# A decoder layer on one core: the scan's D term on TensorE with ScalarE's copy, and the convolution's latest tap on ScalarE

## The chip, the cores and the metric

One core of a Trainium2 chip. The time is that of one execution on the device in microseconds (us), from the first to the last instruction with the launch's small rest around it; of several runs the median is told. The core has five engines with queues of their own: TensorE (PE; its weight loads are PEld), VectorE (DVE), ScalarE (ACT), GpSimd (POOL) and SyncE (SP), which starts most transfers.

## The reference, cut to what matters

The layer is a Mamba block, a cross attention and a mixture of experts, each with a residual and a layer norm. x is 4 x 512 x 256. Only the Mamba block is touched:

```python
xz = jnp.einsum('bld,ed->ble', x, in_proj_w)
xi, z = jnp.split(xz, 2, axis=-1)                       # 512 channels each
xc = conv over time, 4 taps per channel, of xi, + conv_b
xc = _silu(xc)
dt, Bm, Cm = jnp.split(einsum(xc, x_proj_w), [64, 64 + 16], axis=-1)
delta = softplus(dt @ dt_proj_w.T + dt_proj_b)
deltaA, deltaBu = exp(delta * A), delta * Bm * xc       # 16 states per channel
h = a * h + bu;  y = sum over the states of h * c       # the scan, step by step in time
y = y + xc * D
y = y * _silu(z)
out = einsum(y, out_proj_w)
```

## The kernel before, in words

Channels lie on the 128 partitions, so the 512 channels are four chunks `c`; time, 512 steps, is the free dimension; the four sequences are four batches `b`. Every engine has a program written out by hand, in which waits on counters (semaphores) set the order.

**Part 1, the projections and the convolution.** TensorE projects a chunk of `xi` into one of two PSUM banks (`inner_rows`, L671). ScalarE copies it to SBUF behind three columns of zeros (L1071), VectorE convolves it with four operations: the latest tap and the bias by a `tensor_scalar` (L1470), then three taps by `scalar_tensor_tensor`, each adding to the one before (L1475). ScalarE's SiLU gives `xc` (L1077). From `xc` TensorE makes the raw delta, B and C; ScalarE takes |v| and max(v, 0) of the delta (L1093, L1094), exp and ln; GpSimd prepares a short series (L1301, L1303), and VectorE finishes the softplus with it (L1495, L1497, L1499, L1502, L1504). This is a loop with three passes and a rest: in pass `b` the softplus of batch `b` and the convolution of batch `b + 1` are done. On ScalarE the order in a pass is: |v| and max(v, 0), the four copies, exp, ln, the SiLUs; on VectorE: the convolution, then the softplus. VectorE's L1497 waits for GpSimd's L1303, which waits for ScalarE's exp.

**Part 2, the scan.** The 16 states are taken two at a time, so a chunk is 8 units and a batch 32 units `u`. For a unit ScalarE makes exp(delta * A) in PSUM (`dA`, L1144, two units ahead), GpSimd makes delta * B * xc in SBUF (L1332, into a ring of eight), VectorE scans (L1531). TensorE spreads the two rows of C over all partitions by a matmul with a one-hot matrix (L720), and VectorE multiplies the states by it (L1573); for units 1 and 4 of each chunk (`ASIDE`) ScalarE copies C (L1136) and GpSimd multiplies (L1338) instead. TensorE adds the products of the 8 units up in the PSUM bank `ybank`, by matmuls with the identity (`add_states`, L744). Behind a chunk's last sum VectorE does `skip_rows` (L1555): gate = xc * D + ybank, into SBUF. It stands in VectorE's program behind the product of the next chunk's unit 0, that is at units 8, 16 and 24 and at unit 0 of the next batch. That operation is also what sets `ybank` free for the next chunk (`gate_st`). TensorE projects z (L730), ScalarE applies SiLU in place (L1129, with a table load on each side, since the table of exp doesn't have it), and VectorE multiplies (`gated`, L1563). Output projection and residual (L752, L1538) and the norm of batch `b - 1` are threaded into batch `b`.

TensorE does per unit: spread C of unit `u`, then add the states of unit `u - 1` (or of `u - 3` where GpSimd multiplied), then what `OUT` and `Z_AT` have at that unit. The rings and the single bank for C tie the engines together: C of unit `u` may be spread only when C of unit `u - 1` has been read.

**Part 3**, attention and experts, isn't touched.

## Time and profile before

| | us |
|---|---|
| median of 3 runs (1342.64 to 1343.33) | 1342.65 |
| profiled execution, its own time | 1340.85 |
| span of the profiled execution | 1339.0 |
| VectorE, TensorE, ScalarE, GpSimd busy in the span | 901.2, 1111.5, 684.3, 644.5 |

The span is what the profile's times count from and in; the execution's own time is 1.85 us longer. Mean granted clock of TensorE in the span is 0.933 of full speed. In the rows below a matmul in fp32 shows as two records, so that "x4" is two matmuls; an operation's duration runs to the end of its writing, and the next one of the same engine can start a little before that, so the step from start to start is shorter than the duration.

### The profile page before, as it was taken

What the parts mean: (1) busy time and instruction counts of PE and PEld (TensorE: products, weight loads), DVE (VectorE), ACT (ScalarE), POOL (GpSimd) and SP (SyncE); (2) the same over time, 40 slices, a digit from 0 to 9 for tenths busy, and PEclk for the clock granted to TensorE, in tenths of its full rate; (3) what the DMA queues carried; (4) which work ended last, traced back from release to release, by engine and by line L of the source; (5) the groups of instructions that cost most, each with busy time, mean ns of one, the idle gap of its engine ahead of it and who ended that gap; (6) DMA issues with size and microseconds to landing.
All of it is one profiled execution on the core that took longest, in us unless ns stands there. A gap on an engine that the chain in (4) does not pass through costs nothing.

```text
span 1339.0 us, 17239 instructions
## 1 busy us (share of the span) xinstructions
PE 1111.5 (83%) x5106; PEld 614.2 (46%) x5107; DVE 901.2 (67%) x1393; ACT 684.3 (51%) x1191; POOL 644.5 (48%) x398
## 2 busy tenths in 40 slices
PE   6755078888788788888999999999956999999990
PEld 2221023343333234334333434434446999999980
DVE  4888699999999999977766677766154323323225
ACT  3555446546655755642666565676522344334322
POOL 0222599899899899942324234221012333333322
PEclk9887599899899999998999999999977999999995
DMA  5100110300200110018244433420591111111115
GB/s 178 64 1 1 73 74 0 126 0 17 101 24 16 63 63 16 0 49 267 93 147 138 144 122 124 125 84 14 187 375 39 36 35 39 35 35 37 34 32 188
DMA packets 59694, 107.08 MB, mean 80 GB/s; under 512 B 11270, under 2 KB 40374, under 8 KB 57330
## 3 DMA queue, kind: packets, MB, share of 16 engines
q1 hardware_dynamic: 48474, 89.44, 19.9%
q0 software_dynamic: 8784, 14.46, 3.7%
q10 hardware_dynamic: 2384, 2.56, 0.5%
q8 instruction: 24, 0.39, 0.1%
q14 instruction: 28, 0.23, 0.1%
HBM read 84.10 MB, written 24.46 MB: 81 GB/s over the span
## 4 chain that ended last, share of the span: by engine, by line
PE 50%; issue 12%; DVE 12%; POOL 10%; DMA 2%; ACT 2%; ACTq 0%; DVEq 0%; POOLq 0%; SPq 0%
PE bank L1023 11%; PE bank L1034 10%; POOL arena L1332 8%; PE bank L840 4%; PE bank L853 4%; PE bank L828 4%; PE bank L842 3%; PE bank L744 3%; DVE arena L1531 3%; DVE arena L1573 3%; PE bank L811 2%; PE bank L795 2%; PE bank L867 1%; PE bank L921 1%; PE bank L720 1%
## 5 line engine op out<-in xcount | busy, mean ns | idle before, releaser
L1332 POOL TENSOR_TENSOR arena<-arena 128x1024 f32<-128x1024 f32 x128 | 297.5, 2357 | 3.0 <-POOL arena L1325 2.6
L1531 DVE TENSOR_TENSOR_SCAN arena<-bank,arena 128x1024 f32<-128x1024 f32 x128 | 290.5, 2276 | 9.1 <-ACT bank L1144 9.1
L744 PE MATMUL bank<-arena,cst 128*128 128x512 f32 x512 | 246.4, 615 | 0.4
L1144 ACT ACTIVATE bank<-arena 128x511 f32 (+1 forms) x256 | 165.5, 680 | 135.8 <-DVE arena L1531 135.5
L1608 DVE CUSTOM_DVE_ANT_0 arena<-bank,arena 128x512 bf16<-128x512 f32 x256 | 172.7, 688 | 87.8 <-PE bank L828 87.1
L1192 ACT ACTIVATE arena<-bank 128x512 f32<-128x512 f32 x256 | 151.7, 598 | 109.0 <-PE bank L842 105.3
L720 PE MATMUL bank<-arena,onehot 96*128 (+1 forms) x256 | 81.4, 401 | 108.0 <-DVE arena L1573 94.7
L1269 ACT ACTIVATE arena<-bank,arena 128x128 f32<-128x128 f32 x312 | 89.2, 368 | 141.0 <-PE bank L1023 141.0
L1023 PE MATMUL bank<-arena 128*128 128x128 f32 x1248 | 147.4, 277 | 0.9 <-DVE arena L1823 0.9
L744 PEld LDWEIGHTS bank<-arena,cst 128*128 128x128 f32 x512 | 100.5, 198 | 99.5 <-issue 82.9
L1023 PEld LDWEIGHTS bank<-arena 128*128 128x128 f32 x1248 | 143.9, 193 | 1.6 <-DVE arena L1823 0.9
L1034 PE MATMUL bank<-arena 128*128 x624 | 141.6, 379 | 0.0
L1829 DVE TENSOR_TENSOR arena<-bank,arena 128x256 f32<-128x256 f32 x39 | 16.6, 425 | 174.7 <-PE bank L1034 174.7
L1443 POOL DMA_INDIRECT results<-arena,place_of x39 | 41.6, 1068 | 179.5 <-DVE arena L1829 179.5
L1034 PEld LDWEIGHTS bank<-arena 128*128 128x128 f32 x624 | 115.2, 190 | 15.2
L1573 DVE TENSOR_TENSOR arena<-arena,bank 128x1024 f32<-128x1024 f32 x96 | 114.9, 1197 | 9.3 <-PE bank L720 9.3
L720 PEld LDWEIGHTS bank<-arena,onehot 96*128 96x128 bf16 x256 | 19.8, 100 | 193.6 <-DVE arena L1573 151.2
L828 PE MATMUL bank<-arena 111*128 111x512 bf16 x256 | 99.5, 391 | 5.5 <-DVE arena L1608 4.8
L840 PE MATMUL bank<-arena 111*128 111x512 bf16 x256 | 98.6, 385 | 0.9 <-ACT arena L1192 0.8
L842 PE MATMUL bank<-arena,identb 128*128 128x512 bf16 x256 | 97.6, 381 | 0.0
L1338 POOL TENSOR_TENSOR arena<-arena 128x1024 f32<-128x1024 f32 x32 | 75.4, 2355 | 30.6 <-ACT arena L1136 30.6
L853 PE MATMUL bank<-arena 128*32 128x512 f32 x512 | 68.2, 605 | 0.7 <-ACT arena L1192 0.7
(203 smaller groups left out, 1453.1 us busy)
## 6 DMA issues: line engine op xcount, KB each, us to landing
arena<-b_rows SPq DMA_DIRECT2D x16, 1024.0 KB, 4.7
arena<-in_we SPq DMA_DIRECT2D x16, 1024.0 KB, 13.3
arena<-oper SPq DMA_DIRECT2D x31, 448.0 KB, 6.7
oper<-arena SPq DMA_DIRECT2D x84, 128.0 KB, 2.0
arena<-in_mask SPq DMA_DIRECT2D x4, 1024.0 KB, 5.5
arena<-in_maskT SPq DMA_DIRECT2D x4, 1024.0 KB, 5.7
arena<-results SPq DMA_DIRECT2D x8, 512.0 KB, 6.7
arena<-inv_rows POOLq DMA_DIRECT2D x15, 256.0 KB, 5.2
```

The source lines that it names most:

```text
L744: last = nc.tensor.matmul(ybank, ident, hs[:, u % RH, j, :], start=q == 0 and j == 0, stop=q == NQ - 1 and j == QN - 1)
L828: nc.tensor.matmul(bank[m % 2][:, :], qk[0:R_END, 0, k % G, j, t * P:(t + 1) * P], qk[0:R_END, 1, k % G, j, :], start=True, stop=True).the ...
L840: nc.tensor.matmul(o, qk[0:R_END, 1, k % G, j, t * P:(t + 1) * P], qk[0:R_END, 0, k % G, j, :], start=True, stop=False)
L842: nc.tensor.matmul(o, identb[:, :], mk[:, b % 2, t, :], start=False, stop=True).then_inc(s2_mm, 1)
L1023: last = nc.tensor.matmul(o, w1c[:, s, k * FF + m * P:k * FF + (m + 1) * P], xsT[:, s, k, :], start=k == 0, stop=k == DC - 1)
L1034: last = nc.tensor.matmul(bank[4 + s][:, 0:D], hT[:, s, m, :], w2[:, bass.ds(e, 1), m, :].rearrange("p o d -> p (o d)"), start=m == 0, sto ...
L1144: last = nc.scalar.activation(dA[:, u % RA, j, 1:], delta[:, c, tok(b, L - 1, 1)], ACT.Exp, scale=A_neg[:, c, n:n + 1])
L1192: nc.scalar.activation(pe_[:, j, (TT * k + t) % 3, :], bank[2 + n % 2][:, :], ACT.Exp, scale=HD ** -0.5).then_inc(ex_done, 1)
L1332: nc.gpsimd.tensor_tensor(hs[:, u % RH], dx[:, c % 2:c % 2 + 1, :].broadcast_to([P, QN, L]), Ball[:, q * QN:(q + 1) * QN, :], ALU.mult).th ...
L1531: nc.vector.tensor_tensor_scan(h, banks[:, u % RA * QN * L:(u % RA + 1) * QN * L], h, 0.0, ALU.mult, ALU.add).then_inc(scan_done, 1)
L1573: nc.vector.tensor_tensor(hs[:, u % RH], hs[:, u % RH], Cp, ALU.mult).then_inc(hc_done, 1)
L1608: nc.vector.tensor_tensor_reduce(junk[:, m % 2, :], bank[m % 2][:, :], mq[:, k // G % 2, t, :], -1.0, 3e38, ALU.add, ALU.min, negm[:, k % ...
```

## The change

The D term becomes a matmul. GpSimd makes, ahead of the scan, a 128 x 128 diagonal matrix of D for each chunk (`diag_d`), and TensorE begins each chunk's sum in `ybank` with `diag_d` times `xc`; the states are added to it. The finished sum is copied to `gate` by ScalarE (`keep_y`), at unit 2 of the next chunk, behind the exponentials of that unit; VectorE's `skip_rows` is gone.

The convolution's first operation becomes an activation: ScalarE reads the bank a second time, with the tap as scale and the bias as bias, into `conv`; VectorE keeps three operations, and waits for `xi_out`, which now comes behind the second reading.

```diff
--- before.py
+++ after.py
@@ -227,6 +227,7 @@
         zs = place([IC, L])
         gate = place([2, L])
         xtok = place([TT, D])
+        diag_d = place([IC, P])
         assert at[0] <= TOP_AT
 
         CS_AT, CS_STEP = DI * 2, DC * 2 * DI + IC * (RK + 3 * ROWS) - DI * 2
@@ -704,7 +705,7 @@
             dt_project(B - 1)
 
 
-            pe.wait_ge(set0, 3)
+            pe.wait_ge(set0, 3 + IC)
             pe.wait_ge(parts_done, SEED + B)
             pe.wait_ge(dt_out, SEED + IC * B)
 
@@ -736,13 +737,14 @@
                 c, q = u // NQ, u % NQ
                 if q == 0:
                     pe.wait_ge(gate_st, SEED + IC * b + c)
+                    nc.tensor.matmul(ybank, diag_d[:, c, :], xc[:, c, tok(b)], start=True, stop=False)
                 if u in ASIDE:
                     pe.wait_ge(hp_done, SEED + len(ASIDE) * b + ASIDE.index(u) + 1)
                 else:
                     pe.wait_ge(hc_done, SEED + (UNITS - len(ASIDE)) * b + on_dve(u) + 1)
                 for j in range(QN):
                     last = nc.tensor.matmul(ybank, ident, hs[:, u % RH, j, :],
-                                            start=q == 0 and j == 0, stop=q == NQ - 1 and j == QN - 1)
+                                            start=False, stop=q == NQ - 1 and j == QN - 1)
                 last.then_inc(y_done, 1)
 
             def out_project(b, t):
@@ -1068,7 +1070,9 @@
                 for c in range(IC):
                     act.wait_ge(xi_mm, SEED + IC * b + c + 1)
                     act.wait_ge(conv_done, SEED + IC * (b - 1) + c + 1)
-                    nc.scalar.activation(xi[:, c, TAPS - 1:], bank[c % 2][:, :], ACT.Copy).then_inc(xi_out, 1)
+                    nc.scalar.activation(xi[:, c, TAPS - 1:], bank[c % 2][:, :], ACT.Copy)
+                    nc.scalar.activation(conv[:, c, :], bank[c % 2][:, :], ACT.Identity, bias=conv_b[:, c:c + 1],
+                                         scale=conv_w[:, c, TAPS - 1:TAPS]).then_inc(xi_out, 1)
 
             def convolved(b):
                 for c in range(IC):
@@ -1135,6 +1139,11 @@
                     act.wait_ge(hp_done, SEED + len(ASIDE) * b + i)
                     nc.scalar.activation(cs, Cp, ACT.Copy).then_inc(cs_done, 1)
 
+                def keep_y(b, c):
+                    act.wait_ge(y_done, SEED + UNITS * b + NQ * (c + 1))
+                    act.wait_ge(gate_done, SEED + IC * b + c - 1)
+                    nc.scalar.activation(gate[:, c % 2, :], ybank, ACT.Copy).then_inc(gate_st, 1)
+
                 for u in range(UNITS):
                     c, q = u // NQ, u % NQ
                     act.wait_ge(scan_done, SEED + UNITS * b + u - RA + 1)
@@ -1144,6 +1153,10 @@
                         last = nc.scalar.activation(dA[:, u % RA, j, 1:], delta[:, c, tok(b, L - 1, 1)], ACT.Exp,
                                                     scale=A_neg[:, c, n:n + 1])
                     last.then_inc(da_done, 1)
+                    if u >= NQ + 2 and u % NQ == 2:
+                        keep_y(b, u // NQ - 1)
+                    if u == 2 and not first_batch:
+                        keep_y(b - 1, IC - 1)
                     if u - 2 in ASIDE:
                         keep_c(u - 2)
                     if u in SILU_AT:
@@ -1154,6 +1167,9 @@
             batch(0, True)
             with act.Fori(1, B) as b:
                 batch(b, False)
+            act.wait_ge(y_done, SEED + UNITS * B)
+            act.wait_ge(gate_done, SEED + IC * B - 2)
+            nc.scalar.activation(gate[:, (IC - 1) % 2, :], ybank, ACT.Copy).then_inc(gate_st, 1)
 
             def keep_x1(i):
                 act.wait_ge(xt_mm, i + 1)
@@ -1315,6 +1331,8 @@
                 nc.gpsimd.tensor_tensor(shift[:, :], shift[:, :], rs[:, :], ALU.mult).then_inc(shift_done, 1)
 
             pool.wait_ge(delta_done, SEED + B)
+            for c in range(IC):
+                nc.gpsimd.tensor_scalar(diag_d[:, c, :], ident, D_skip[:, c:c + 1], 1.0, ALU.mult, ALU.mult).then_inc(set0, 1)
 
             def batch(b, first_batch):
                 for u in range(UNITS):
@@ -1465,13 +1483,10 @@
             def convolve(b):
                 for c in range(IC):
                     dve.wait_ge(xi_out, SEED + IC * b + c + 1)
-                    dve.wait_ge(xc_done, SEED + IC * (b - 1) + c + 1)
-                    w = TAPS - 1
-                    nc.vector.tensor_scalar(conv[:, c, :], xi[:, c, w:w + L], conv_w[:, c, w:w + 1],
-                                            conv_b[:, c:c + 1], ALU.mult, ALU.add).then_inc(conv_st, 1)
                     for k in range(1, TAPS):
                         w = TAPS - 1 - k
-                        dve.wait_ge(conv_st, SEED + (TAPS - 1) * (IC * b + c) + k)
+                        if k > 1:
+                            dve.wait_ge(conv_st, SEED + (TAPS - 2) * (IC * b + c) + k - 1)
                         nc.vector.scalar_tensor_tensor(
                             conv[:, c, :], xi[:, c, w:w + L], conv_w[:, c, w:w + 1], conv[:, c, :], ALU.mult,
                             ALU.add).then_inc(conv_done if k == TAPS - 1 else conv_st, 1)
@@ -1549,12 +1564,6 @@
                 for t in range(TT):
                     nc.vector.bn_aggr(mv[:, t, :], stats[:, t, :]).then_inc(mv_done, 1)
 
-            def skip_rows(b, c):
-                dve.wait_ge(y_done, SEED + UNITS * b + NQ * (c + 1))
-                dve.wait_ge(gate_done, SEED + IC * b + c - 1)
-                nc.vector.scalar_tensor_tensor(gate[:, c % 2, :], xc[:, c, tok(b)], D_skip[:, c:c + 1],
-                                               ybank, ALU.mult, ALU.add).then_inc(gate_st, 1)
-
             def gated(b, c):
                 dve.wait_ge(gate_st, SEED + IC * b + c + 1)
                 dve.wait_ge(zs_done, SEED + IC * b + c + 1)
@@ -1571,12 +1580,8 @@
                         dve.wait_ge(scan_done, SEED + UNITS * b + u + 1)
                         dve.wait_ge(c_mm, SEED + UNITS * b + u + 1)
                         nc.vector.tensor_tensor(hs[:, u % RH], hs[:, u % RH], Cp, ALU.mult).then_inc(hc_done, 1)
-                    if u and u % NQ == 0:
-                        skip_rows(b, u // NQ - 1)
                     if u in GATE_AT:
                         gated(b, GATE_AT.index(u))
-                    if not first_batch and u == 0:
-                        skip_rows(b - 1, IC - 1)
                     if not first_batch and u == 1:
                         gated(b - 1, IC - 1)
                     if not first_batch and u - 1 in OUT:
@@ -1589,7 +1594,6 @@
             batch(0, True)
             with dve.Fori(1, B) as b:
                 batch(b, False)
-            skip_rows(B - 1, IC - 1)
             gated(B - 1, IC - 1)
 
             def parts_of(b, i, o):
```

On ScalarE, at the third chunk boundary of the first batch (units 26 and 27: L1144, now L1153, are the exponentials, L1129, now L1133, the SiLU of z with its table load), before:

```order
L1144 ACTIVATE bank<-arena 128x511 [waits scan_done]
L1144 ACTIVATE bank<-arena 128x511
L1129 ACT_TABLE_LOAD
L1129 ACTIVATE bank<-bank 128x512 [waits z_mm]
L1144 ACT_TABLE_LOAD [waits scan_done]
L1144 ACTIVATE bank<-arena 128x511 x2
```

and with the change:

```order
L1153 ACTIVATE bank<-arena 128x511 [waits scan_done]
L1153 ACTIVATE bank<-arena 128x511
L1145 ACTIVATE arena<-bank 128x512 [waits gate_done,y_done]
L1133 ACT_TABLE_LOAD
L1133 ACTIVATE bank<-bank 128x512 [waits z_mm]
L1153 ACT_TABLE_LOAD [waits scan_done]
L1153 ACTIVATE bank<-arena 128x511 x2
```

The copy of the sum (L1145), with its wait for TensorE's last sum, now stands ahead of the SiLU's table load.

On TensorE, at a chunk boundary of the first batch (L720, now L721, spreads C; L744, now L746, adds states), before:

```order
L720 MATMUL bank<-arena,onehot 128x512 [waits hc_done]
L720 MATMUL bank<-arena,onehot 128x512
L744 MATMUL bank<-arena,cst 128x512 [waits hc_done,gate_st]
L744 MATMUL bank<-arena,cst 128x512
L720 MATMUL bank<-arena,onehot 128x512 [waits cs_done]
```

and with the change:

```order
L721 MATMUL bank<-arena,onehot 128x512 [waits hc_done]
L721 MATMUL bank<-arena,onehot 128x512
L740 MATMUL bank<-arena 128x512 [waits gate_st]
L746 MATMUL bank<-arena,cst 128x512 [waits hc_done]
L746 MATMUL bank<-arena,cst 128x512
L721 MATMUL bank<-arena,onehot 128x512 [waits cs_done]
```

The D term (L740) takes over the wait for the free bank, and stands ahead of the next spreading of C.

On VectorE, one chunk of the convolution in the loop of part 1, before:

```order
L1468 REGISTER_ALU [waits xi_out]
L1470 TENSOR_SCALAR arena<-arena 128x512 [waits xc_done]
L1474 ISA
L1475 SCALAR_TENSOR_TENSOR arena<-arena 128x512 [waits conv_st]
L1474 REGISTER_ALU
L1475 SCALAR_TENSOR_TENSOR arena<-arena 128x512 [waits conv_st]
L1474 REGISTER_ALU
L1475 SCALAR_TENSOR_TENSOR arena<-arena 128x512 [waits conv_st]
```

and with the change:

```order
L1490 SCALAR_TENSOR_TENSOR arena<-arena 128x512 [waits xi_out]
L1489 ISA
L1490 SCALAR_TENSOR_TENSOR arena<-arena 128x512 [waits conv_st]
L1489 REGISTER_ALU
L1490 SCALAR_TENSOR_TENSOR arena<-arena 128x512 [waits conv_st]
```

Four operations with three waits for one another become three with two; the wait for ScalarE is now on the first of the three.

## Rows read from the trace of the kernel before

**Rows 1.** Stretches of the whole run: us, busy us (xinstructions) by engine, clock, DMA share, GB/s
```profile
0.00:156.00 156.00, 86.08 (x162) 29.76 (x163) 115.49 (x109) 76.31 (x100) 28.55 (x16) 0.82 0.16 53
...
374.00:483.00 109.00, 89.80 (x242) 38.85 (x241) 105.27 (x76) 63.83 (x89) 99.67 (x49) 0.97 0.12 43
```

**Rows 2.** Instructions of one line: count, duration ns min/median/max, first and last start us
```profile
L1555 DVE SCALAR_TENSOR_TENSOR arena<-arena,bank x16: 731/740/748, 191.0 to 595.5; 128x512 f32<-128x512 f32 x16
...
L1470 DVE TENSOR_SCALAR arena<-arena x16: 540/542/2121, 12.5 to 111.1; 128x512 f32<-128x512 f32 x16
...
L1475 DVE SCALAR_TENSOR_TENSOR arena<-arena x48: 750/752/4882, 13.0 to 114.7; 128x512 f32<-128x512 f32 x48
...
L1093 ACT ACTIVATE arena<-bank,arena x16: 685/697/722, 30.6 to 133.9; 128x512 f32<-128x512 f32 x16
```

**Rows 3.** Timeline, all engines, third chunk boundary of batch 2: start us, us, instructions [idle before]
```profile
457.59 1.28 ACT L1129 ACT_TABLE_LOAD   x1
457.75 1.88 PE L744 MATMUL bank<-arena,cst 128*128 128x512 f32 x4
...
459.47 1.88 PE L730 MATMUL bank<-xx,arena 128*128 x4
...
460.48 0.74 DVE L1555 SCALAR_TENSOR_TENSOR arena<-arena,bank 128x512 f32<-128x512 f32 x1
...
461.14 2.28 DVE L1531 TENSOR_TENSOR_SCAN arena<-bank,arena 128x1024 f32<-128x1024 f32 x1
...
461.39 0.58 ACT L1129 ACTIVATE bank<-bank 128x512 f32<-128x512 f32 x1 [2.52 <-PE bank L730]
...
464.61 2.29 DVE L1531 TENSOR_TENSOR_SCAN arena<-bank,arena 128x1024 f32<-128x1024 f32 x1 [1.19 <-ACT bank L1144]
```

**Rows 4.** The same timeline, TensorE behind that boundary
```profile
461.62 1.88 PE L744 MATMUL bank<-arena,cst 128*128 128x512 f32 x4
...
465.58 0.60 PE L720 MATMUL bank<-arena,onehot 96*128 x2 [2.07 <-ACT arena L1136]
...
468.07 1.04 PE L720 MATMUL bank<-arena,onehot 96*128 x2 [1.89 <-DVE arena L1573]
```

**Rows 5.** Stretch behind that pause, columns as in rows 1
```profile
468.00:474.00 6.00, 5.93 (x9) 2.46 (x10) 6.00 (x5) 2.23 (x4) 6.00 (x3) 0.50 0.44 147
```

**Rows 6.** Timeline, VectorE's wait for TensorE late in batches 0, 1 and 2
```profile
260.16 1.22 DVE L1573 TENSOR_TENSOR arena<-arena,bank 128x1024 f32<-128x1024 f32 x1 [0.63 <-PE bank L720]
...
368.82 1.22 DVE L1573 TENSOR_TENSOR arena<-arena,bank 128x1024 f32<-128x1024 f32 x1 [1.17 <-PE bank L720]
...
477.76 1.22 DVE L1573 TENSOR_TENSOR arena<-arena,bank 128x1024 f32<-128x1024 f32 x1 [1.46 <-PE bank L720]
```

**Rows 7.** Timeline, second pass of the loop ahead of the scan, three engines
```profile
72.85 0.60 ACT L1071 ACTIVATE arena<-bank 128x512 f32<-128x512 f32 x1 [1.12 <-PE bank L671]
...
79.60 4.55 POOL L1303 TENSOR_TENSOR arena<-arena 128x2048 f32<-128x2048 f32 x1
...
79.83 6.45 DVE L1475 SCALAR_TENSOR_TENSOR arena<-arena 128x512 f32<-128x512 f32 x3
...
87.33 2.28 DVE L1497 SCALAR_TENSOR_TENSOR arena<-arena 128x2048 f32<-128x2048 f32 x1
```

**Rows 8.** Timeline, first pass of that loop
```profile
40.19 0.60 ACT L1071 ACTIVATE arena<-bank 128x512 f32<-128x512 f32 x1 [1.12 <-PE bank L671]
...
46.76 4.82 POOL L1303 TENSOR_TENSOR arena<-arena 128x2048 f32<-128x2048 f32 x1
...
53.97 2.29 DVE L1497 SCALAR_TENSOR_TENSOR arena<-arena 128x2048 f32<-128x2048 f32 x1
```

**Rows 9.** Timeline, third pass of that loop
```profile
114.25 4.82 POOL L1303 TENSOR_TENSOR arena<-arena 128x2048 f32<-128x2048 f32 x1
...
120.68 2.28 DVE L1497 SCALAR_TENSOR_TENSOR arena<-arena 128x2048 f32<-128x2048 f32 x1
```

**Rows 10.** Timeline, GpSimd, the one operation on a 128x128 tile
```profile
13.82 0.29 POOL L1295 CAST identb<-cst 128x128 bf16<-128x128 f32 x1
```

## The prediction

> **What bounds the kernel now.** I read the stretches first. The change touches two of the three parts of the run: the projections and convolutions (0 to 156 us) and the scan (156 to 597 us). In the first part VectorE is busy 115.5 of 156 us and TensorE's granted clock averages 0.82; in one batch of the scan, batch 2, VectorE is busy 105.27 of 109.0 us, GpSimd 99.67, TensorE 89.80, ScalarE 63.83 [rows 1]. So VectorE is nearly full in the scan, GpSimd close behind, and ScalarE has room for 45 us. What is left on VectorE, 3.7 us per batch, is waits at a few places, and the reader should look at two of them. At the third chunk boundary VectorE waits 1.19 us for ScalarE's exponentials, which stand behind a SiLU that waits for TensorE [rows 3]. Some 13 us later it waits for TensorE, which then runs at half clock [rows 5, 6].
>
> Then the lines. The D term is one VectorE operation of 740 ns, 16 times (L1555). The convolution's first operation is 542 ns, 16 times (L1470), and three of 752 ns follow it, one of which has taken 4,882 ns (L1475) [rows 2]. Last, the timeline of the first part shows why: the long one lasts until GpSimd's own long operation is over [rows 7].
>
> **The change, part by part.**
>
> Scan, VectorE. The D term's operation holds VectorE 0.66 us, from 460.48 to the start of the scan behind it at 461.14 [rows 3]. 15 of the 16 lie inside the loops, one at each chunk boundary; the 16th is at the very end. Where VectorE is working back to back, all that follows moves up by 0.66. At the third boundary of each batch it can't: the scan at 464.61 starts when ScalarE's exponential allows it, so 0.66 less on VectorE is 0.66 more of waiting. That leaves 15 - 4 = 11 boundaries, 11 x 0.66 = 7.3 us gained.
>
> Scan, ScalarE. It gets 16 copies of 0.60 us (a copy of the same shape takes that [rows 7]), each behind a wait for the sum of the chunk. The next exponentials and the copy of C stand behind that wait. At three boundaries of four the exponentials are issued two units ahead, so I cost this at nothing; if that cover went, rival 4 has the price. At the third the copy comes before the SiLU. TensorE's last sum ends at 457.75 + 1.88 = 459.63, the copy at 460.23, and the table load, which now hides behind the wait for TensorE, at 461.51, where the SiLU starts at 461.39 today [rows 3]. That costs 0.12 us four times, 0.5 us.
>
> Scan, TensorE. 16 matmuls more. Two of this size take 1.88 us [rows 4], so 0.94 each, 15 us in all, on an engine with 19 us to spare per batch. In a batch they delay the sums and, since the engine works in order, the broadcast of the next C. VectorE reads that broadcast only behind the following scan of 2.28 us, so a delay of 0.94 is hidden unless the broadcast is already late. In return the new matmul waits for ScalarE's copy where the sum waited for VectorE. I take nothing; the other end is a broadcast that is late at one boundary of each batch, 4 x 0.94 = 3.8 us, which alone would give 1339.2 and stays in the range. The last chunk's copy on ScalarE (0.60) takes the place of VectorE's 0.74 on the way out of the scan: nothing.
>
> GpSimd makes four 128 x 128 diagonals between the last delta and the first product of the scan, and VectorE's first scan waits for that product, so this lies on the path. The nearest row is a cast of that tile, 0.29 us [rows 10]: 4 x 0.29 = 1.2 us lost. None of the rows has a per-partition scalar on GpSimd; I keep double, 2.3 us, for the range, and nothing as the other end.
>
> The clock. Behind the third boundary TensorE stops at 463.50 and, but for one 0.60 us broadcast, does nothing until 468.07 [rows 4]; then it runs at 0.50, its lower level of 1.2 GHz, for 6 us [rows 5]. VectorE's waits for it late in batches 0, 1 and 2 are 0.63 + 1.17 + 1.46 = 3.3 us [rows 6]. The new matmul, 0.94, falls into this pause and shortens 4.57 us to about 3.6. No row tells whether that keeps the clock up. The ends are nothing and 3.3 us gained; I take the share by which the pause shrinks, a fifth, 0.7 us.
>
> Part before the scan. VectorE loses 4 x 0.54 = 2.2 us per batch, and ScalarE reads the bank twice: a biased read is 697 ns [rows 2] and back to back it adds some 0.6. This loop doesn't simply wait for VectorE. ScalarE's exponential starts only after its last copy, GpSimd's product after the exponential, and VectorE's next long step (L1497) after that product. In the second pass the product ends at 79.60 + 4.55 = 84.15. The convolution, stuck meanwhile, ends only at 86.28, and L1497 starts 1.05 us later at 87.33, after the comparison ahead of it [rows 7]. Without 2.2 us the convolution is over before GpSimd begins, and L1497 follows the product by 1.05. But the product comes later. In this pass and the third, TensorE's third chunk waits for the first bank to be read, so ScalarE's second readings delay the last copy by two times 0.6; in the first pass TensorE is ahead, and it is once. So:
> - first pass: 46.76 + 4.82 + 0.6 + 1.05 = 53.23 for 53.97, 0.7 gained [rows 8];
> - second pass: 84.15 + 1.2 + 1.05 = 86.40 for 87.33, 0.9 gained [rows 7];
> - third pass: 114.25 + 4.82 + 1.2 + 1.05 = 121.32 for 120.68, 0.6 lost [rows 9].
>
> Together 1.0 us gained. The first convolution, ahead of the loop, is worth between nothing and 2.2 - 0.7 = 1.5; I take nothing, since the clock of 0.82 in this part [rows 1] says TensorE is at half speed for a third of it and its matmuls come next.
>
> Here a rule speaks against the change. Measured, VectorE needs 542 ns for the step and ScalarE 697 ns for a biased read of the same size [rows 2]. The Trainium skill, "ScalarE: Activation LUTs", section "Rules for kernel authors", says to put add and mul on VectorE, not on ScalarE; per operation the trace agrees. By the rule alone the step would be 16 x 0.155 = 2.5 us dearer. I count it only where ScalarE is on the path, as above; rival 3 is the case in which it is so throughout.
>
> **The sum.** -7.3 + 0.5 + 1.2 - 0.7 - 1.0 = -7.3 us. The profiled execution took 1340.85 us (span 1339.0 and 1.85 around it), which gives 1333.5; the median of the runs is 1.8 us above that execution, so against it 1342.65 - 7.3 = 1335.4 us.
>
> **The rivals.**
> 1. The clock stays up. The extra matmul is enough and the whole 3.3 us comes back, 2.6 more than counted: 1332.8 us. For it: the pause shrinks. Against: 3.6 us with one short matmul is still a pause. The Trainium skill, "TensorE: Matmul & The Clock Gate", Part 1, says the clock is throttled by default and released by activity; by that rule more work on TensorE favours this rival, and the low clock behind the pause [rows 5] agrees.
> 2. GpSimd is the real pace. It is busy 99.67 of 109.0 us [rows 1], with its waits for ScalarE's copies of C on top. If its products are what VectorE's scans follow, the 0.66 turn into waits for GpSimd and the 6.8 us of the scan are lost: 1342.2 us. Against: its idle 9.3 us are waits for work that VectorE releases earlier now.
> 3. ScalarE's second reading sets the pass. If the convolution doesn't delay L1497 as read above, each of three passes is 1.2 us longer instead of 1.0 shorter together: 4.6 us more, 1340.0 us.
> 4. Slower: ScalarE's queue. The copy's wait for the sum holds back the exponentials. If the sum comes so late that the exponentials of the next unit but one miss their scan, each of the 11 good boundaries becomes like the third, with a wait of 1.19 us [rows 3] and no 0.66 gained: 11 x 1.85 = 20.4 us, 1355.8 us. It decides when the copy ends less than 1.3 us (one pair of exponentials) before VectorE is ready for that scan. Against: ScalarE is idle 45 us of 109.
>
> That the steps stay on VectorE after all is excluded by the order of the instructions.
>
> **How the numbers follow.** Forecast 60%, rivals 1 to 4: 20, 7, 7 and 6%. A measurement of this kernel tells about 0.2% (2.7 us) from no change. Forecast and rival 1 are faster by more; rivals 2 and 3 are within it; rival 4 is slower: 0.80, 0.14, 0.06. The low end is rival 1 with the first convolution's 1.5 us and without the 0.5 at the third boundary: 1330.8. The high end is the forecast without the clock's 0.7, with the diagonals at double (1.2 more) and with the boundary at the batch's start lost in three batches (2.0): 1339.3, put at 1339.5. Outside lie rivals 2, 3 and 4, 20%.
>
> **What would show it.** Right: VectorE's scans follow each other without the 0.74 us operation; its wait for ScalarE at the third boundary grows from 1.19 to about 2.0; a batch is near 107 us instead of 109.0; the scan starts within 1 us of its old time; the long convolution operation of 4.9 us is gone. Wrong: new waits of VectorE for ScalarE at the other boundaries (rival 4) or for GpSimd (rival 2); L1497 later in all three passes (rival 3); four diagonals of more than 2.3 us; or half-clock stretches in new places.

## The result, and the profile after

The changed kernel takes 1329.78 us (median of 4 runs, 1328.42 to 1332.59) where the kernel before takes 1342.64 in the same session (4 runs): a ratio of 0.9911, with a 95% interval of 0.9896 to 0.9925. That is faster, as forecast, but by 12.9 us (11.9 by the ratio) instead of 7.3, and 1.0 us below the low end of the range. The profiled execution took 1328.65 us (span 1326.8) against 1340.85 before, 12.2 less. By stretch of the run:

| stretch | before | after | change | forecast |
|---|---|---|---|---|
| start to the end of the last delta | 155.88 | 150.46 | -5.4 | -1.0 |
| from there to the first scan (diagonals) | 4.00 | 5.30 | +1.3 | +1.2 |
| first scan to the end of the last gated product | 437.14 | 428.13 | -9.0 | -7.5 |
| from there to the end | 741.98 | 742.91 | +0.9 | 0 |

Here are a batch of the scan and the half-clock stretch behind its third boundary in the stretches view (columns as in rows 1), to lay beside [rows 1, 5]:

```profile
368.00:474.00 106.00, 90.81 (x250) 40.14 (x249) 102.74 (x73) 65.72 (x92) 99.43 (x49) 0.98 0.12 45
...
458.00:459.00 1.00, 1.00 (x4) 0.66 (x3) 1.00 (x1) 0.21 (x1) 1.00 (x1) 0.89 0.00 0
459.00:462.00 3.00, 3.00 (x5) 0.89 (x5) 3.00 (x3) 1.30 (x2) 3.00 (x2) 0.50 0.27 46
462.00:465.00 3.00, 3.00 (x8) 1.39 (x7) 3.00 (x3) 2.57 (x4) 3.00 (x3) 0.97 0.74 303
```

A batch is now 105.9 us long (third boundary to third boundary: 348.48 to 454.39) instead of 108.1 to 109.0. TensorE still falls to 1.2 GHz behind that boundary, for some 3.4 us (the last three rows together) where it was some 6.8 in this batch before.

The instructions of the lines that answer to [rows 2] (count, duration ns min/median/max, first and last start us):

```profile
L1490 DVE SCALAR_TENSOR_TENSOR arena<-arena x48: 744/752/817, 12.7 to 107.2; 128x512 f32<-128x512 f32 x48
L1074 ACT ACTIVATE arena<-bank,arena x16: 771/774/859, 11.8 to 103.1; 128x512 f32<-128x512 f32 x16
L1145 ACT ACTIVATE arena<-bank x15: 597/597/599, 187.1 to 555.2; 128x512 f32<-128x512 f32 x15
L1335 POOL TENSOR_SCALAR arena<-cst,arena x4: 374/378/383, 150.6 to 151.6; 128x128 f32<-128x128 f32 x4
```

The convolution's longest operation is 817 ns instead of 4,882: the stall is gone from it. ScalarE's second reading takes 774 ns, its copy of the sum 597, and a diagonal on GpSimd 378, between the forecast's 0.29 and its doubled bound.

The third boundary of batch 2 in the timeline of ScalarE and VectorE, and VectorE's late waits behind it in batches 0 to 2, to lay beside [rows 3, 6]:

```profile
449.26 0.60 ACT L1145 ACTIVATE arena<-bank 128x512 f32<-128x512 f32 x1 [2.10 <-PE bank L746]
449.87 1.28 ACT L1133 ACT_TABLE_LOAD   x1
451.17 0.58 ACT L1133 ACTIVATE bank<-bank 128x512 f32<-128x512 f32 x1
451.77 1.28 ACT L1153 ACT_TABLE_LOAD   x1
453.06 1.30 ACT L1153 ACTIVATE bank<-arena 128x511 f32 x2
...
454.39 2.29 DVE L1546 TENSOR_TENSOR_SCAN arena<-bank,arena 128x1024 f32<-128x1024 f32 x1 [2.04 <-ACT bank L1153]
...
254.46 1.22 DVE L1582 TENSOR_TENSOR arena<-arena,bank 128x1024 f32<-128x1024 f32 x1 [0.30 <-PE bank L721]
...
360.37 1.22 DVE L1582 TENSOR_TENSOR arena<-arena,bank 128x1024 f32<-128x1024 f32 x1 [0.20 <-PE bank L721]
...
466.27 1.22 DVE L1582 TENSOR_TENSOR arena<-arena,bank 128x1024 f32<-128x1024 f32 x1 [0.19 <-PE bank L721]
```

The wait for ScalarE is 2.04 us in all four batches; the forecast said about 2.0. The late waits are 0.30, 0.20, 0.19 and 0.19, together 0.9, instead of 3.3.

The three passes of the loop ahead of the scan, VectorE's timeline at the comparison (L1510) and the long step behind it (L1512), to lay beside [rows 7 to 9]:

```profile
45.88 5.09 DVE L1510 TENSOR_SCALAR arena<-arena 128x2048 int32<-128x2048 f32 x1 [2.46 <-ACT arena L1105]
50.90 2.28 DVE L1512 SCALAR_TENSOR_TENSOR arena<-arena 128x2048 f32<-128x2048 f32 x1
...
78.18 4.98 DVE L1510 TENSOR_SCALAR arena<-arena 128x2048 int32<-128x2048 f32 x1 [2.46 <-ACT arena L1105]
83.08 2.28 DVE L1512 SCALAR_TENSOR_TENSOR arena<-arena 128x2048 f32<-128x2048 f32 x1
...
110.38 4.98 DVE L1510 TENSOR_SCALAR arena<-arena 128x2048 int32<-128x2048 f32 x1 [2.46 <-ACT arena L1105]
115.28 2.28 DVE L1512 SCALAR_TENSOR_TENSOR arena<-arena 128x2048 f32<-128x2048 f32 x1
```

The stall sits in the comparison now, and ahead of it VectorE waits 2.46 us for ScalarE: VectorE has time to spare in every pass. From one delta's end to the next, a pass takes 32.19 and 32.22 us instead of 33.42 and 33.32; the first, from the first reading of |v| (30.56 before, 28.46 after) to its delta, 32.18 instead of 33.16.

### The profile page after: what moved, and what is told of

It is laid out like the page before. It is cut to its first block, busy times and chain, and to the rows that moved or that the text cites. A ratio compares the mean times of both kernels' runs of the same rounds, so it can differ in the third digit from the quotient of the medians.

```text
span 1326.8 us, 17241 instructions
## 1 busy us (share of the span) xinstructions
PE 1109.7 (84%) x5106; PEld 618.4 (47%) x5139; DVE 875.4 (66%) x1361; ACT 702.0 (53%) x1223; POOL 646.4 (49%) x402
## 4 chain that ended last, share of the span: by engine, by line
PE 52%; issue 15%; POOL 14%; DVE 11%; ACT 4%; DMA 3%; ACTq 0%; POOLq 0%; DVEq 0%; SPq 0%
POOL arena L1350 11%; PE bank L1025 11%; PE bank L1036 10%; PE bank L842 4%; PE bank L855 4%; PE bank L830 4%; PE bank L844 3%; PE bank L746 3%; PE bank L813 2%; PE bank L797 2%; PE bank L672 2%; DVE arena L1546 2%; DVE arena L1582 2%; PE bank L869 1%; PE bank L923 1%
## 5 line engine op out<-in xcount | busy, mean ns | idle before, releaser
L746 PE MATMUL bank<-arena,cst 128*128 128x512 f32 x512 | 241.1, 604 | 0.0
L1153 ACT ACTIVATE bank<-arena 128x511 f32 (+1 forms) x256 | 165.5, 681 | 107.8 <-DVE arena L1546 107.4
L721 PE MATMUL bank<-arena,onehot 96*128 (+1 forms) x256 | 79.6, 393 | 98.3 <-DVE arena L1582 66.3
L746 PEld LDWEIGHTS bank<-arena,cst 128*128 128x128 f32 x512 | 99.2, 194 | 99.2 <-issue 88.0
L721 PEld LDWEIGHTS bank<-arena,onehot 96*128 96x128 bf16 x256 | 19.2, 99 | 183.7 <-DVE arena L1582 125.9
L1356 POOL TENSOR_TENSOR arena<-arena 128x1024 f32<-128x1024 f32 x32 | 75.5, 2358 | 21.9 <-ACT arena L1140 21.3
L844 PE MATMUL bank<-arena,identb 128*128 128x512 bf16 x224 | 85.2, 380 | 0.0
L1451 POOL DMA_INDIRECT arena<-x_rows,fetch x39 | 60.8, 1560 | 17.9 <-issue 11.6
```

What stands on the lines that cost most here:

```text
L746: last = nc.tensor.matmul(ybank, ident, hs[:, u % RH, j, :], start=False, stop=q == NQ - 1 and j == QN - 1)
L844: nc.tensor.matmul(o, identb[:, :], mk[:, b % 2, t, :], start=False, stop=True).then_inc(s2_mm, 1)
L1153: last = nc.scalar.activation(dA[:, u % RA, j, 1:], delta[:, c, tok(b, L - 1, 1)], ACT.Exp, scale=A_neg[:, c, n:n + 1])
```

## The experiments

Each run was timed in up to five rounds beside the kernel before on the same chip, except two taken for their profile. Of each edit the lines that matter are shown, and "..." marks a cut. "Scan part" is the stretch from the first scan to the end of the last gated product.

**One half of the change at a time.** First the D term alone; against the changed kernel, the convolution is put back:

```diff
-                    nc.scalar.activation(xi[:, c, TAPS - 1:], bank[c % 2][:, :], ACT.Copy)
-                    nc.scalar.activation(conv[:, c, :], bank[c % 2][:, :], ACT.Identity, bias=conv_b[:, c:c + 1],
-                                         scale=conv_w[:, c, TAPS - 1:TAPS]).then_inc(xi_out, 1)
+                    nc.scalar.activation(xi[:, c, TAPS - 1:], bank[c % 2][:, :], ACT.Copy).then_inc(xi_out, 1)
...
+                    nc.vector.tensor_scalar(conv[:, c, :], xi[:, c, w:w + L], conv_w[:, c, w:w + 1],
+                                            conv_b[:, c:c + 1], ALU.mult, ALU.add).then_inc(conv_st, 1)
```

> The D term alone is changed (diagonal matrix, ScalarE's copy of the sum); the convolution stays as before. If the front loop and the scan take their gains apart from each other: the front loop ends where it did before (last delta at 155.9 us of the span, within 0.5), the diagonals cost 1.4, and the stretch from the first scan to the last gated product is shorter by 9, of which 7.3 is VectorE's time at 11 boundaries and about 2 is TensorE's clock; total about 1335 (ratio 0.994). If the scan's part is worth only VectorE's 7.3, about 1337. If the scan's gain came from the convolution (an earlier or different phase of the clock), the scan part is within 1 us of before's 436.5 and the total above 1341.

Ratio 0.9938 (0.9923 to 0.9952): 8.3 us. Last delta at 155.46, first scan 5.28 behind it, scan part 428.0 with late waits of 0.26, 0.19, 0.19 and 0.19. So the gain of the scan belongs to the D term, with the clock's share.

Then the convolution alone (the change's lines for the convolution, put into the kernel before):

> The convolution alone is changed (latest tap and bias by ScalarE from PSUM); the D term stays on VectorE. If the front loop's gain is the convolution's own: last delta at 150.5 to 151 us (5 earlier than before), half clock absent from the first x projection (20 to 24 us) and from the third pass (102 to 106 us), the scan part unchanged within 1 us of 436.5, total about 1337.5 (ratio 0.996). If only the 1.0 that the prediction took is the convolution's, 1341.7, and the other 4 us came with the D term.

Ratio 0.9982 (0.9970 to 0.9994): 2.4 us; with the 8.3 that makes 10.7 of the 11.9 that the ratio gives the whole change, the same within the intervals. Last delta at 152.02, passes of 32.19, 32.22 and 32.22 us, scan part 437.1 as before. So the passes' gain is the convolution's. The profiled execution (1335.22 us) is the fastest of twelve with a median of 1340.59, so the gain in time is read from the ratio and not from this profile. That the half clock would be absent from the first x projection missed: the clock there was 0.66 from 20 to 24 us.

**Does half clock ahead of the scan cost the kernel before anything?** My first reading of the two profiles was that it did: before, the clock is 0.57 at 20 to 24 us and 0.72 at 100 to 106, after it is 1.00 in both. Spare products in the kernel before hold it up:

```diff
+                    if c == 2 and not isinstance(b, int):
+                        spare_work(b, 3)
                     pe.wait_ge(xi_out, SEED + IC * b + c - 1)
...
+                spare_work(b, 3)
                 for c in range(IC):
                     pe.wait_ge(xc_done, SEED + IC * b + c + 1)
```

> The kernel before with three spare products into an unused PSUM bank ahead of the first wait of each x projection, and three ahead of the third chunk's projection in passes 2 to 4. If half clock in the first x projection (20 to 24 us) and in the third pass (102 to 106 us) cost the kernel before time of its front loop: the granted clock is 1.0 in both, the last delta ends 1.5 to 3 us earlier than 155.88, the total falls by as much (1340 to 1341). If ScalarE, VectorE and GpSimd set the passes whatever TensorE's clock is: the clock rises and the last delta stays at 155.9 within 0.5.

Ratio 1.0006 (0.9996 to 1.0016). The stretches view of the kernel before and of this run:

```profile
20.00:24.00 4.00, 3.58 (x5) 1.11 (x6) 3.84 (x7) 1.41 (x3) 0.00 (x0) 0.57 0.00 0
100.00:106.00 6.00, 3.47 (x5) 1.65 (x6) 3.26 (x5) 2.99 (x7) 0.00 (x0) 0.72 0.00 0
```

```profile
20.00:24.00 4.00, 3.03 (x7) 0.74 (x6) 3.83 (x8) 1.19 (x3) 0.00 (x0) 1.00 0.00 0
100.00:106.00 6.00, 5.82 (x14) 2.38 (x13) 2.90 (x5) 3.94 (x8) 0.00 (x0) 1.00 0.01 3
```

The clock is up in both, and the last delta ends at 156.31. In the third pass GpSimd's product now ends 20.4 us behind the delta instead of 21.9, and the pass still takes 33.4. (In the second the spare products delay the third chunk's projection, so that pass proves nothing.) That theory fell: in the kernel before the half clock of these two stretches is hidden.

**What sets a pass?** The second reading alone, into a spare tile, without relief for VectorE, which goes on behind the first reading as before:

```diff
-                    nc.scalar.activation(xi[:, c, TAPS - 1:], bank[c % 2][:, :], ACT.Copy).then_inc(xi_out, 1)
+                    nc.scalar.activation(xi[:, c, TAPS - 1:], bank[c % 2][:, :], ACT.Copy).then_inc(xi_kept, 1)
+                    nc.scalar.activation(again[:, c % 2, :], bank[c % 2][:, :], ACT.Identity, bias=conv_b[:, c:c + 1],
+                                         scale=conv_w[:, c, TAPS - 1:TAPS]).then_inc(xi_out, 1)
...
-                    dve.wait_ge(xi_out, SEED + IC * b + c + 1)
+                    dve.wait_ge(xi_kept, SEED + IC * b + c + 1)
```

> The kernel before with ScalarE's second reading of each bank (scaled and biased) into a spare tile, and VectorE's convolution unchanged, released by the first reading; only the cost of the second reading is added. If VectorE's own convolution and the time in which GpSimd's operations stall it set passes 2 and 3 in the kernel before: the second reading hides there, the two passes together change by less than 0.7, the total by less than 1. If ScalarE's chain to GpSimd's product sets them: 1.2 longer in each of passes 2 and 3 and 0.6 in the first, the total 3 us slower.

Ratio 1.0013 (1.0001 to 1.0026). Passes 33.18, 33.95 and 33.29 us; the second met half clock in the third chunk's projection (8 products in 5.34 us instead of 3.70), the third did not and is as long as before. The total is 1.8 us longer, between the two expectations; of the 5.1 us that the profiled span is longer than the first one before, 0.4 lie ahead of the scan and the rest in the scan and behind it, where nothing was changed. And the relief alone, by a kernel that leaves out the latest tap's factor and the bias and so doesn't compute the layer:

```diff
-                    nc.vector.tensor_scalar(conv[:, c, :], xi[:, c, w:w + L], conv_w[:, c, w:w + 1],
-                                            conv_b[:, c:c + 1], ALU.mult, ALU.add).then_inc(conv_st, 1)
...
+                            conv[:, c, :] if k > 1 else xi[:, c, TAPS - 1:TAPS - 1 + L], ALU.mult,
```

> The kernel before without VectorE's first step of the convolution and without a second reading: the latest tap's factor and the bias are left out (the row is added as it is). The first convolution is shorter by the four steps, 2.2 us, and its last SiLU comes 2.2 earlier. If the change's passes are set by ScalarE's chain, longer by its second readings: passes 1 to 3 are shorter than with the convolution's part alone by about 1 each (31.2 instead of 32.2 us), so the last delta ends 4 us before it, near 148. If VectorE still sets the passes: they are 32.2 as with the convolution's part alone.

Ratio 0.9928 (0.9914 to 0.9941). VectorE's last step of each delta, in the timeline of the kernel with the convolution's part alone (L1503 of its text) and of this one (also L1503):

```profile
59.88 2.29 DVE L1503 TENSOR_TENSOR arena<-arena 128x2048 f32 x1
92.10 2.29 DVE L1503 TENSOR_TENSOR arena<-arena 128x2048 f32 x1
124.32 2.29 DVE L1503 TENSOR_TENSOR arena<-arena 128x2048 f32 x1
```

```profile
57.37 2.29 DVE L1503 TENSOR_TENSOR arena<-arena 128x2048 f32 x1
88.56 2.29 DVE L1503 TENSOR_TENSOR arena<-arena 128x2048 f32 x1
119.73 2.29 DVE L1503 TENSOR_TENSOR arena<-arena 128x2048 f32 x1
```

A pass is 32.22 us with the second reading and 31.19 and 31.17 without. So the second reading does cost 1.0 a pass, but only once VectorE is relieved; in the kernel before a pass is set by VectorE, whose convolution and whose stall under GpSimd's operations add up to the same 33.3 wherever they meet.

**What shortens the half-clock stretch in the scan?** First, in the kernel before, a doubled identity product at each chunk's start:

```diff
+                if q == 0:
+                    nc.tensor.matmul(ybank, ident, hs[:, u % RH, 0, :], start=True, stop=True)
```

> The kernel before with the first identity product of each chunk's sum issued twice: TensorE gets one more 512-column product (some 0.22 us) at each of 16 chunk starts, nothing else moves. If it is TensorE's occupation behind a boundary that holds the clock, the late waits behind the third boundary (0.63, 1.17, 1.46 before) fall to 0.2 to 0.4 and the total falls by 1 to 2.5 (about 1341). If the extra product is only work: the same time, or slower by up to 0.22 at each place where VectorE waits for TensorE late (four, so up to 0.9).

Then, in the kernel before, a spare product at the very place of the diagonal's:

```diff
                     pe.wait_ge(gate_st, SEED + IC * b + c)
+                    nc.tensor.matmul(ybank, ident, xc[:, c, tok(b)], start=True, stop=True)
```

> The kernel before with one spare product of the convolved row (512 columns, against the identity) at the place where the change puts the diagonal's: behind the wait for the D term's end, ahead of the wait for the chunk's first product. Its sum is overwritten. If a product in TensorE's pause behind the third boundary is what shortens the half-clock stretch: VectorE's late waits there fall from 0.63, 1.17 and 1.46 to 0.2 to 0.4, a batch from 108.7 to about 107.7, the total by 2 to 3 us. If the shorter stretch comes from the rest of the change (the scans standing closer, the copy on ScalarE): the late waits stay near 1.3 as in the run with the identity's product doubled, and the total is the same.

The extra product took some 0.9 us in either (the 0.22 of the first expectation was too small), and the pause behind the third boundary of batch 2 shrank from 4.57 us to 3.71 in the second. Late waits of 0.19, 1.31, 1.51 and 0 in the one, 0.19, 1.35, 1.54 and 0 in the other: as long as before in batches 1 and 2, and the scan part 437.5 and 437.6. The stretches view of the second, batch 2:

```profile
464.00:467.00 3.00, 1.06 (x4) 0.12 (x2) 2.30 (x2) 3.00 (x6) 1.31 (x1) 1.00 0.00 0
467.00:468.00 1.00, 0.00 (x0) 0.00 (x0) 1.00 (x1) 1.00 (x3) 1.00 (x1) 0.76 0.00 0
468.00:474.00 6.00, 5.84 (x9) 2.46 (x10) 6.00 (x5) 2.23 (x4) 6.00 (x4) 0.50 0.33 141
```

So in batches 1 and 2 of these profiles the extra product did not shorten the stretch. Both kernels are faster all the same: 0.9974 (0.9964 to 0.9984) and 0.9978 (0.9964 to 0.9991). No stretch of their profiles accounts for those 3 us. But the first profile of the kernel before (1340.85 us) is of a fast execution, as the medians beside these runs are 1343.35 and 1342.13. And the profiled executions here are not typical ones: their mean granted clocks are 0.934 and 0.935, where the 52 runs of the kernel before beside them have 0.929 to 0.935; of the other executions, 11 of 11 with the doubled product and 9 of 11 with the spare one have 0.936 to 0.943. With the spare product, the seven at 0.938 and more took 1336.9 to 1339.0 us, the five below 1340.0 to 1344.9. So the gain goes with a higher clock, in executions that no profile shows. Where in them the clock is higher, and so whether the extra product does shorten the stretch in most of them, stays open. Two more profiles:

> The kernel with the spare product at the diagonal's place once more, for its profile. Its times are 3 us below those of the kernel before, while its first profile shows the same late waits (0.19, 1.35, 1.54, none). If the spare product does shorten the half-clock stretch in most executions, this profile has two or more short stretches (3.4 us) more than the first, and late waits of 0.2. If not: again 6.8 us in at least two batches.

> The kernel before once more, for its profile. If the place at which TensorE's clock falls behind the third boundary is not fixed by the program: it differs by some tenths of a us to some us from the first profile (1.0, 2.1 and 2.6 us behind the boundary's second scan in batches 0 to 2), and VectorE's late waits (0.63, 1.17, 1.46, none) with it. If the program fixes it: the same within 0.1.

The spare product's second profile repeats its first (0.19, 1.29, 1.51, 0), again at a clock of 0.935. In the kernel before the clock falls 1.5, 2.4, 2.8 and 3.0 us behind the boundary's second scan, where the first profile had 1.0, 2.1 and 2.6, with waits of 0.91, 1.32, 1.52 and 0. Where it falls is not fixed by the program. In the profiles of kernels with the old D term, falls up to 2.89 us behind that scan began stretches of some 6.8 us, those at 2.92 us and later stretches of some 3.4, with a late wait of 0.2 or none. Batch 0 with the extra products is of the second kind: it fell at 4.2 to 4.3 us, so a short stretch does not need the changed D term.

> The changed kernel once more, on the chip of the last variant, for its times over more runs and a second profile. If the short half-clock stretch is a property of the changed batch's length: again 3.4 us in all four batches, falling 4.2 to 4.7 us behind the boundary's second scan, late waits 0.2 to 0.3, the scan part 427 to 428 us. If the first profile was a lucky phase: stretches of 6.8 us among them and late waits of 1 and more. Last delta at 150.5 to 151.5 us if the front loop's gain is its own.

Ratio 0.9895 (0.9878 to 0.9912). Second profile of the changed kernel: falls at 4.8, 4.5, 4.4 and 4.3 us, 3.4 us long each, late waits of 0.34, 0.22, 0.19 and 0.20. The first had 4.7, 4.5, 4.4 and 4.3. With the D term alone and with early diagonals (below) it is the same: 16 of 16 batches in four profiles. The batches are 105.9 us, the falls 105.8 apart, so they keep their place; in the kernel before it moves by 0.3 to 1.1 from batch to batch. I read the place of the fall as the cause of the stretch's length; it was not varied by itself, and whether the batch's new length or the product sets the place is not shown. The changed scan doesn't always keep it: in one more profile of it (spare products ahead of the loop, below) two batches have no half clock, one has a long stretch with a late wait of 1.12, one a short one.

But the last delta ends at 154.0 in this execution, not at 150.5. TensorE's timeline at the first x projection, in the first profile of the changed kernel and in this one:

```profile
20.05 3.71 PE L682 MATMUL bank<-arena 128*64 x8 [3.41 <-ACT arena L1081]
```

```profile
20.72 6.56 PE L682 MATMUL bank<-arena 128*64 x8 [3.40 <-ACT arena L1081]
```

The same eight products, with a granted clock of 1.00 and of 0.61 from 18 to 26 us. From the start of the last SiLU of the first convolution to the first reading of |v| it is 6.5 us in the first, 9.8 in the second. Over seven profiles with the new convolution (and no spare products) it is 6.5 to 9.8, on the average 8.2; over seven with the old one 6.5 to 8.2, on the average 6.8. The first convolution is over 1.65 us sooner (start of the first copy to start of the last SiLU: 12.26 before, 10.61 after), and on these averages some 1.4 of that is given back here. That the earlier start brings the low clock is not shown: the kernel without the tap starts as early and has 6.5 in its one profile. Spare products ahead of the loop, in the changed kernel:

```diff
+            for _ in range(4):
+                nc.tensor.matmul(bank[2][:, :], in_w[:, 0, 0:P], xT[:, 0, 0], start=True, stop=True)
             with pe.Fori(0, B - 1) as b:
                 x_project(b)
```

> The changed kernel with four spare products into an unused PSUM bank ahead of the first x projection (before the loop). If the first convolution's 1.65 us are gained on VectorE and given back, in part of the executions, by TensorE at half clock in the first x projection (last SiLU to first reading of |v|: 6.5 us at full clock, 7.7 to 9.8 where the clock is low, 8.2 on the average of the profiles): here 6.5 to 6.6 with the clock at 1.0 from 18 to 28 us, and the times are lower than the changed kernel's by about 1.6 (1328.3, ratio 0.988). If the low clock there costs nothing that isn't waited for elsewhere: the same times as with the change.

Ratio 0.9915 (0.9900 to 0.9930), no gain. The clock is 1.00 and the eight products take 3.65 us, but they start at 21.19, behind the spare ones: 7.2 us to the first |v|. That half clock there costs time was shown (3.71 against 6.56 us); a cheap way around it was not found.

**The diagonals, and ScalarE's queue.** The diagonals made at the program's start:

```diff
+            pool.wait_ge(ld_small, 16)
+            for c in range(IC):
+                nc.gpsimd.tensor_scalar(diag_d[:, c, :], ident, D_skip[:, c:c + 1], 1.0, ALU.mult, ALU.mult).then_inc(set0, 1)
...
             pool.wait_ge(delta_done, SEED + B)
-            for c in range(IC):
```

> The changed kernel with GpSimd's four diagonals made at the program's start, in space of their own. If they lay on the path: the first scan starts 4.0 us behind the last delta as in the kernel before, instead of 5.3, and the total is 1.3 to 1.4 lower than the changed kernel's (ratio to the kernel before 0.990). If something else holds the first scan: still 5.3, the total as with the change.

Ratio 0.9896 (0.9881 to 0.9911); the first scan starts 4.00 us behind the last delta, so the diagonals did lie on the path; the total can't be told from the changed kernel's (0.9911 and 0.9895). On top of it, three orders at the third boundary (the third entry of Z_AT is 23 for 24 in all):

```diff
-        SILU_AT = (15, 20, 26, 31)
+        SILU_AT = (15, 20, 25, 31)
```

> The changed kernel with early diagonals, and the third chunk's z projection and SiLU one unit earlier each (units 23 and 25 instead of 24 and 26). If VectorE's 2.04 us at the third boundary come from the SiLU's table load standing behind ScalarE's copy of the sum: the wait falls below 0.5, a batch from 105.9 to about 104, the total by 7 to 8 us against early diagonals alone (about 1321, ratio 0.985). The batch's length moves the place of the half-clock stretch: if that stretch gets long again (6 us and more instead of 3.4), VectorE's late waits for TensorE behind the boundary come back with 1 to 1.5 each and half of the gain is lost (1325). If ScalarE is late there whatever stands in its queue, the wait stays near 2 and the total the same.

```diff
+                    if u == 26:
+                        gate_rows(2)
                     if u >= NQ + 2 and u % NQ == 2:
                         keep_y(b, u // NQ - 1)
...
-                    if u in SILU_AT:
+                    if u in SILU_AT and u != 26:
```

> The changed kernel with early diagonals, the third z projection one unit earlier (23 for 24), the SiLU at its unit 26 but ahead of the copy of the sum. If the order of copy and SiLU is what costs: the wait at the third boundary falls below 0.5 as with the SiLU at unit 25, total about 1321 to 1325. If the projection had to come earlier but the two table loads (1.28 each) between two pairs of exponentials are what holds the scan: the wait falls only to about 1 and the total by 4 us.

0.9896 (0.9878 to 0.9914) and 0.9905 (0.9889 to 0.9921): both missed. The wait at the boundary falls only to 1.50 and 1.47. In the one the SiLU at 25 waits 4.2 us for its projection, with the next exponentials behind it; in the other the copy waits 1.6 us for a sum that now comes behind the projection. (The profiled execution of the first is its fastest, 1324.41 us; its scan has no half clock, and its other four, at lower mean clocks, took 1325.9 to 1329.6. So part of that miss may be the clock's.) So the copy went behind the exponentials:

```diff
-                    if u >= NQ + 2 and u % NQ == 2:
+                    if u in (NQ + 2, 2 * NQ + 2, 3 * NQ + 3):
                         keep_y(b, u // NQ - 1)
```

> Early diagonals, the third z projection one unit earlier (23), the SiLU at unit 26 and ScalarE's copy of the third chunk's sum behind the exponentials of unit 27 instead of ahead of them. If the copy's wait for the sum, in ScalarE's queue, is what is left of VectorE's wait at the third boundary (1.47 with the SiLU ahead of the copy): that wait falls below 0.3, a batch to about 104.3, the total by 5 to 6 us against early diagonals alone (about 1323.5, ratio 0.986). If the copy's later end now holds TensorE's next diagonal product and the broadcast behind it: VectorE waits there for TensorE instead, 0.5 to 1.5 a batch, and most of the gain is lost. If the half-clock stretch moves to a place where it is long: late waits of 1 to 1.5 in each batch, about 1328.

Ratio 0.9861 (0.9845 to 0.9878), 1324.63 us, 5.5 below the changed kernel on the same chip: the fastest version here. VectorE and TensorE in its timeline, batch 2:

```profile
449.47 4.46 DVE L1547 TENSOR_TENSOR_SCAN arena<-bank,arena 128x1024 f32<-128x1024 f32 x2
455.05 1.22 DVE L1583 TENSOR_TENSOR arena<-arena,bank 128x1024 f32<-128x1024 f32 x1 [1.12 <-PE bank L721]
...
451.67 1.12 PE L740 MATMUL bank<-arena 128*128 x2 [1.30 <-ACT arena L1145]
```

Two scans follow each other without a wait for ScalarE; in its place VectorE waits 1.12 for the broadcast, which stands behind the diagonal product, which waits for the later copy. The scan of this execution has no half clock either; how much of the 5.5 us is the clock's was not taken apart. With the four spare products as well:

> The variant with early diagonals, the third z projection at unit 23 and the late copy of the third sum, with the same four spare products. Its own profile had 9.3 us from the last SiLU to the first |v|. If those products hold the clock: 6.5, and the total lower by about 1.6 on the average (1323, ratio 0.985). If not: 1324.6 as without them.

Ratio 0.9883 (0.9863 to 0.9902), no gain. The spare products waited 0.97 us for a load, and the stretch to the first |v| was 8.0, where it was 9.3 without them; but the part behind the scan, which is the same program, took 745.9 us in this execution and 741.6 in the one without them.

## Why the prediction was right in direction and short in size

**Scan, VectorE and ScalarE: held.** Without the late waits the scan part lost 9.0 - 2.4 = 6.6 us; the forecast's -7.3 and +0.5 make 6.8. The wait at the third boundary grew by 0.85, the 0.66 that VectorE gave up and 0.19 for the copy (0.12 forecast). No wait came up at another boundary, and none for GpSimd but at the first scan, so rivals 2 and 4 fell.

**The clock, "a fifth, 0.7 us": mis-sized.** It gave back 3.3 - 0.9 = 2.4 us in the profiled execution. The pause did shrink, in batch 2 from 4.57 us to 3.90 (453.95 to 457.85), but rival 1's clock that stays up is not what happened: it still falls, later and for half as long. A pause as short without the change (3.71 us) left the long stretch in batches 1 and 2 of the profiles, so the shorter pause alone does not explain it there; the higher clock of the other executions with an extra product keeps the question open. The Trainium skill, "TensorE: Matmul & The Clock Gate", Part 1, says that activity releases the clock; the spare products ahead of the scan agree with it (1.00 instead of 0.57 from 20 to 24 us, though the changed kernel has 1.00 there without them), the one behind the boundary did not show it in its profiles (0.50 from 468 to 474 us).

**Loop ahead of the scan, "together 1.0 gained": the step that failed.** The three passes gained 1.0, 1.2 and 1.1 us, 3.3 together, where the steps gave 0.7, 0.9 and a loss of 0.6. The third went wrong most. It added 1.2 to GpSimd's product at 114.25 [rows 9], but that row was itself late: TensorE ran at half clock in that pass (0.72 from 100 to 106 us), which VectorE hid. With full clock in the kernel before (the spare products) it ended 20.4 us behind the delta in that pass. GpSimd's products of the second and third pass after the change:

```profile
77.57 4.51 POOL L1319 TENSOR_TENSOR arena<-arena 128x2048 f32<-128x2048 f32 x1
...
109.76 4.52 POOL L1319 TENSOR_TENSOR arena<-arena 128x2048 f32<-128x2048 f32 x1
```

They end 21.4 us behind the delta in both passes, where it was 20.4 and 21.9. The second readings delayed the product by 1.0 in the second pass, not by 1.2, and a pass without them is 1.0 shorter. Rival 3 fell in its conclusion, though its cost is real: it came out of a relief of 2.2 us, not on top of the old pass.

**First convolution, "nothing": near it on the average, not in the profile.** The pair of profiles shows it at 1.65 plus 0.45 for an input that came earlier; on the average of seven profiles to each side most of the 1.65 goes back to the clock at the first x projection, where the forecast had looked for it. So -5.4 in the table is the upper side of what the loop is worth. The passes' 3.3 and what is left of the first convolution make about 3.6, and the convolution alone measured 2.4 (0.8 to 4.0).

**Diagonals: held** (1.3 for 1.2). **The rest:** the part behind the scan, which the change leaves alone, took 740.3 to 746.0 us over the profiles here; its +0.9 is within that.

In the profiled execution the miss is 4.9 us: 1.7 of clock, 2.3 in the passes and 2.1 at the first convolution, less 1.2 in the other terms. By the ratios, the D term gave 8.3 us where the forecast's terms for it make 6.3, and the convolution 2.4 where they make 1.0. The rule from the Trainium skill, "ScalarE: Activation LUTs", "Rules for kernel authors", to put add and mul on VectorE, is borne out for one operation (774 ns against 542) and not for this kernel: the engine that set the pass was VectorE.

## What to carry to other kernels

A row that ends late is only a base for adding costs if what made it late stays; look up the granted clock ahead of it, and whether another engine covered it. An operation moved to an engine that needs longer for it still pays where the engine it leaves sets the pace. A gain seen in one pair of profiles should be checked in a second execution wherever half clock lies near it, and the time and the mean clock of a profiled execution should be laid beside those of the others. A wait placed in an in-order queue should go behind the work that others wait for.

## What the hardware showed unexpectedly

- Between two executions of one program TensorE's clock fell at places up to 0.6 us apart behind the same boundary, and the same eight products took 3.71 or 6.56 us; that made most of the 3.5 us by which the loop's end moved (150.5 and 154.0).
- While GpSimd's 128x2048 product ran (77.57 to 82.08 us in the second pass after), VectorE's comparison, begun at 78.18 and otherwise 1.22 us long, lasted 4.98, to 1.1 us behind its end.
- An activation with a scale and a bias from memory, one each per partition, took 774 ns where one with a bias alone took 697 [rows 2] (both 128x512 from PSUM; the functions differ, Identity and Abs).
